# Two expert setups that end without SyncE's waits for base rows and weight halves

**Profile.** One profiled execution on the slowest core, in us unless ns is written; L12 is line 12 of the kernel. 1 busy time (PEld: TensorE's weight loads), 2 busy tenths in 40 slices (PEclk: granted clock), 3 DMA queues, 4 the chain that ended last, 5 costly groups with the idle time before them and its releaser, 6 DMA issues. The chain is left out here.

```text
span 978.3 us, 18613 instructions
## 1 busy us (share of the span) xinstructions
PE 724.6 (74%) x6846; PEld 523.7 (54%) x6847; DVE 647.4 (66%) x1350; ACT 641.1 (66%) x1217; POOL 345.1 (35%) x266
## 2 busy tenths in 40 slices
PE   2684661442597838999998559787995998999984
PEld 2552330221476424599998425332453576999984
DVE  3488989999598888755544376884139783545442
ACT  1568947999697858865554349565754753666763
POOL 6720820000000000357776344363003003677753
PEclk9797555555699667999999869756996998999998
DMA  6446770000121319624333256483006832333332
GB/s 193 138 86 190 212 227 10 8 17 0 52 97 50 118 57 312 203 47 64 57 56 47 42 220 227 146 301 131 2 2 239 304 114 65 43 58 60 52 49 25
DMA packets 61394, 105.67 MB, mean 108 GB/s; under 512 B 9705, under 2 KB 43196, under 8 KB 61068
## 3 DMA queue, kind: packets, MB, share of 16 engines
q1 hardware_dynamic: 44940, 88.21, 27.2%
q0 software_dynamic: 16384, 16.53, 10.9%
HBM read 76.84 MB, written 27.87 MB: 107 GB/s over the span
## 5 line engine op out<-in xcount | busy, mean ns | idle before, releaser
L2383 DVE COPY m_xgT<-m_px 128x768 f16<-128x768 f16 (+1 forms) x46 | 22.9, 497 | 121.4 <-PE m_px L2228 121.4
L2350 ACT ACTIVATE m_pu<-m_pu,m_b,m_unit 128x256 f32<-128x256 f32 (+1 forms) x138 | 63.9, 508 | 59.8 <-PE m_pu L2260 58.4
L1140 ACT ACTIVATE a_ex<-m_pieces,a_nb 128x256 bf16<-128x256 f16 x192 | 94.3, 497 | 5.4 <-DVE a_nb L1166 5.4
L2391 DVE SCALAR_TENSOR_TENSOR m_hT<-m_pu,m_unit,m_hT 128x512 f16<-128x512 f32 (+1 forms) x138 | 85.9, 663 | 16.2 <-ACT m_hT L2343 15.9
L977 PE MATMUL a_pp<-a_room 16*128 16x256 bf16 x240 | 56.1, 412 | 39.6 <-DVE m_pieces L1154 31.8
L2354 ACT ACTIVATE m_pu<-m_pu,m_unit 128x512 f32<-128x512 f32 (+1 forms) x69 | 41.2, 597 | 61.9 <-PE m_pu L2260 61.6
L2343 ACT ACTIVATE m_hT<-m_pu,m_unit 128x512 f16<-128x512 f32 (+1 forms) x138 | 81.5, 635 | 0.0
L2194 POOL DMA_INDIRECT m_xg<-xn_d,m_token x70 | 69.8, 998 | 31.8 <-issue 20.6
L2202 POOL DMA_INDIRECT out_h<-m_yo,m_token x39 | 62.1, 1593 | 41.9 <-DVE m_yo L2401 18.6
L2202 POOL DMA_INDIRECT h_d<-m_yo,m_token x39 | 62.1, 1591 | 37.1 <-DVE m_yo L2401 19.5
L2260 PE MATMUL m_pu<-m_xgT,m_w 128*128 128x256 f16 (+1 forms) x690 | 71.1, 263 | 1.3 <-DVE m_xgT L2383 1.3
(11 more groups left out here) (492 smaller groups left out, 1775.4 us busy)
## 6 DMA issues: line engine op xcount, KB each, us to landing
m_pieces<-in_m_w SPq DMA_DIRECT2D x11, 768.0 KB, 5.2
a_early_w<-in_m_w SPq DMA_DIRECT2D x10, 768.0 KB, 5.3
hv_raw<-in_m_w SPq DMA_DIRECT2D x8, 768.0 KB, 6.0
w1h_d<-hv_parts SPq DMA_DIRECT2D x8, 768.0 KB, 4.1
m_w<-w1h_d SPq DMA_DIRECT2D x8, 768.0 KB, 9.7
m_pieces<-in_m_w SPq DMA_DIRECT2D x8, 576.0 KB, 6.1
a_room<-in_m_w SPq DMA_DIRECT2D x8, 576.0 KB, 3.7
hv_raw<-in_m_w SPq DMA_DIRECT2D x8, 576.0 KB, 5.8
```

The source lines that it names most:

```text
L1140: last = act.activation(ex[:, n % 2, r], v16t[:, n, r, :], ACT.Exp, bias=nbt[:, n, r:r + 1], scale=scale, accum_out=sumst[:, n, r:r + 1])
L2350: act.activation(pu[:, u, n, q * w:(q + 1) * w], pu[:, u, n, q * w:(q + 1) * w], ACT.Relu, bias=b1[:, bass.ds(e * FC + 2 * n + q, 1)], sca ...
L2391: last = v.scalar_tensor_tensor(hT[:, u, 1, third], pu[:, u, n, 0:2 * w], unit[:, 1:2], hT[:, u, 0, third], ALU.mult, ALU.subtract)
```

**Starting point.**

| what | value |
|---|---|
| median of 3 runs | 980.3 us (979.98 to 981.95) |
| the profiled execution's own time | 980.29 us |
| its span in the profile | 978.3 us |
| TensorE products, busy | 724.6 us (74%) |
| VectorE, busy | 647.4 us (66%) |
| ScalarE, busy | 641.1 us (66%) |
| GpSimd, busy | 345.1 us (35%) |
| mean granted clock of TensorE | 0.814 of full speed |

**Reference program.**

```python
# layer 0 (rows of h are normalized to x first; h + result goes on)
logits = x @ router_w.T
weights, sel = jax.lax.top_k(softmax(logits), 2)
ys = gelu(x[tokens of the expert] @ w1[e]) @ w2[e]
out = zeros.at[token_idx].add(ys * gate)
# layer 1: relu, biases, and a shared expert for every token
shared = relu(x @ sW1.T + sb1) @ sW2.T + sb2
```

**Patch.** In both layers the end of SyncE's part of the setup keeps only its wait for the stored rows. The wait for the base rows stands in GpSimd's loop part, ahead of the first scatter. The wait for the weight halves (layer 1 alone) stands in TensorE's loop part, between the first tile's transposes and its first products.

```diff
@@ -1778,10 +1778,7 @@
                         for t in range(12, NT):
                             sp.wait_ge(sh.added, t + 1)
                             sp.dma_start(total_d[P * t:P * (t + 1)], c.h[:, t, :]).then_inc(based, 16)
-                    if layer:
-                        sp.wait_ge(ready, 16 * 2 * E)
                     sp.wait_ge(stored, 64)
-                    sp.wait_ge(based, 112 if layer else 64)
 
                 @block.tensor
                 def _(pe):
@@ -2196,6 +2193,8 @@
 
                     def add(m):
                         pool.wait_ge(out, m + 1)
+                        if m == 0:
+                            pool.wait_ge(based, 112 if layer else 64)
                         if m >= 1:
                             pool.wait_ge(stored[(m - 1) % 2], moved((m - 1) // 2, (m - 1) % 2))
                         for j, n in enumerate(columns(m)):
@@ -2316,6 +2315,8 @@
                         down(i, u, bounded(i, u))
 
                     turn_rows(0, 0)
+                    if layer:
+                        pe.wait_ge(ready, 16 * 2 * E)
                     up(0, 0, expert(0, 0))
                     turn_rows(0, 1)
                     step(0, 0)
```

**Effect.** Change in run time: -0.42%.

| | before | after |
|---|---|---|
| median of 9 runs each | 979.98 us (974.51 to 982.22) | 975.31 us (972.06 to 977.99) |
| ratio after to before, 95% interval | | 0.9958 (0.9939 to 0.9977) |
| profiled execution, its time and span | 980.29, 978.3 us | 975.68, 973.9 us |

The ratio is a gain of 0.42%, or 4.1 us of 979.98 us (2.3 to 6.0 us); the two medians lie 4.67 us apart, inside that interval.

What follows compares the result with a forecast made beforehand. The prediction took the last engine to arrive to bound each handover, and TensorE to pace nearly all that follows: wait 1.3 + products 2.4 + transposes 0.3 - ScalarE 0.4 = 3.6 us, giving 976.7 us, range 975.4 to 979.4.

Steps and rivals of the forecast that it cites:

- Layer 0 gives nothing: At layer 0's handover SyncE is not last, standing 11.3 us at the engines' meeting, so removing its waits gains nothing.
- The wait is worth 1.3 us: At layer 1's handover SyncE arrives last; without its wait for base rows, TensorE's idle time falls 1.3 us to 1.4 us.
- The added waits cost nothing: In layer 1's loop, weight halves lie ready and the first scatter comes some 16 us after the base rows: no cost.
- The clock stays up, for 2.7 us: At layer 1's loop start TensorE keeps full clock, saving 2.4 us in the first products and 0.3 us in the transposes.
- the prediction's likeliest case: TensorE's clock stays up at layer 1's handover: 3.6 us gained in all, 976.7 us.
- Less 0.4 us because ScalarE would set the pace: In layer 1's first tiles, with the clock up, ScalarE sets the pace and takes 0.4 us off the gain.
- If the clock falls, only 1.3 us remain: At layer 1's handover the clock falls all the same, leaving the wait's 1.3 us: 979.0 us; chance three in ten.
- The way to slower that the prediction named: Clock falls at layer 1's handover and twice more in TensorE's later idle times, 2.4 us each: 983.8 us; slower 0.04.

**Why the prediction was right in its sum, and where its steps missed.**

The prediction said 976.7 us, a gain of 3.6 us. Measured were 975.3 us and a ratio of 0.9958, a gain of 4.1 us (2.3 to 6.0 us). The 975.3 us lie just under the stated range of 975.4 to 979.4 us. The kernel before was also faster in these runs, at 979.98 us, than the 980.3 us that the sum started from; the ratio applied to 980.3 us gives 976.2 us. That the sum came so near is partly luck: the shorter wait and the clock gave about 2.7 us in the profiles, and the rest of the gain is not explained.

The main cause is layer 1's handover from its setup to its expert loop, in two parts. SyncE no longer holds up the meeting of the engines until the last base rows have landed: TensorE's idle time there fell from 2.71 us to 1.39 us in all three profiles of the changed kernel. And TensorE's clock, which fell to half ahead of or during layer 1's first thirty products in both profiles that keep the wait (5.86 and 5.11 us for the products), fell in two of the four profiles without it (5.00 and 5.05 us) and stayed up in the other two (3.45 us). With layer 1's wait for the base rows moved alone the kernel took 976.5 us against 979.0 us (ratio 0.9972, 0.9952 to 0.9991). With no wait moved and TensorE kept busy by ten useless products the ratio was 0.9959 (0.9937 to 0.9981), so the clock there counts too; but in the profile of that kernel the clock also stayed up among the last small tiles, and this may hold a part of its gain.

Eight profiles were taken. Two keep layer 1's wait for the base rows: the kernel before, and a kernel in which only the other waits were moved. Four move it: three of the changed kernel, and one with that wait moved alone. Two have useless products on TensorE, one of them in the kernel before and one in the changed kernel. What the handover saves is still there at the end: from the setup's last sum to the last scatter the two that keep the wait took 155.83 and 153.21 us, the two without it in which the clock fell 151.07 and 152.05 us, and the two in which it stayed up 150.53 and 149.40 us.

**Layer 0 gives nothing.** The prediction put this down to SyncE standing 11.3 us at layer 0's meeting. In the changed kernel it stands there 11.4 us, and the idle time ahead of layer 0's transposes is 1.00 us as before. With layer 0's wait and the wait for the weight halves moved alone the ratio was 0.9988 (0.9965 to 1.001): no gain is shown, and a part of up to 0.35% is not ruled out by the times. The traces show no wait that could give one.

**The wait is worth 1.3 us.** Right: 2.71 us of idle time less 1.39 us. The added waits cost nothing that shows: the gap between the transposes and the first products is 0.65 us before and 0.66 us after, and the first scatter starts 1.02 us after its result begins to be computed, before and after.

**The clock stays up, for 2.7 us.** This is the step that missed as it was put. It was argued from layer 0, where an idle time of 1.00 us left the clock up, and given seven in ten. Layer 1's clock fell in two of the three profiles of the changed kernel and stayed up in the third, and it stayed up with layer 1's wait moved alone, always with 1.39 to 1.44 us of idle time. Layer 0 itself is no safe example: in one of the eight profiles its clock fell too, and its thirty products took 5.11 us instead of 3.45 us. The prediction also took the loss before from one trace, 5.86 us for the products; in the profile with only the other waits moved they took 5.11 us, behind an idle time of 2.70 us. So the term is a mean over executions. The two profiles in which the clock stayed up are also those whose setup ended earliest, with a last sum at 813.91 and 814.61 us against 816.88 to 817.53 us where it fell; no run shows whether this is more than chance. Against 3.45 us at full clock, and with 0.31 us for the transposes in the kernel before, the loss was 2.72 and 1.66 us in the two profiles that keep the wait, 2.2 us in the mean; in the four without it, it was 1.55, 1.60, 0 and 0 us, 0.8 us in the mean. An estimate from these six profiles is a gain of 1.4 us, where the prediction's likeliest case had 2.7 us.

**Less 0.4 us because ScalarE would set the pace.** Mis-sized: up to the first scatter it is zero. From the setup's last sum to the first scatter the kernel before took 19.00 us, and the changed kernel 14.98 us where the clock stayed up. That is 4.02 us; the idle time (1.32 us), the transposes (0.30 us) and the products (2.41 us) make 4.03 us with nothing taken off.

**If the clock falls, only 1.3 us remain.** By the first profile of either kernel 2.46 us remained, since the products took 5.00 and not 5.86 us. Against the profile with only the other waits moved (17.96 us from the last sum to the first scatter, products of 5.11 us) the second profile of the changed kernel with its 16.58 us gained 1.38 us. Both kernels with the wait in place saw the clock fall, but at different moments: ahead of the transposes in the kernel before (0.80 us for them), behind them in the other (0.49 us). The way to slower that the prediction named, two further falls of the clock in later idle times, did not show: in all three profiles of the changed kernel the clock stood at 1.00 from 840 to 920 us, and among the last small tiles it fell for 3 to 4 us, as in the kernel before.

Wait and clock make about 2.7 us in the mean, inside the measured 2.3 to 6.0 us. The other 1.4 us of the measured mean stay open. From the first to the last scatter the two profiles with the wait took 136.83 and 135.25 us, the four without it 134.42 to 135.49 us, 1.1 us less in the mean; but the ranges overlap, and one scatter that held up the next for 6.20 us in the profile of the kernel before, where the changed kernel had 4.48 us, accounts for most of the 2.3 us between their first profiles.

The Trainium skill, page "TensorE: Matmul & The Clock Gate", part 1, describes a gate with two levels that follows how busy TensorE has lately been. The traces agree: the clock stands at 1.00 or at 0.50, and a value between them, such as the 0.94 of 823 to 825 us in the changed kernel's first profile, is the mean of a stretch that holds a change. The same part says that the gate's observation runs freely and does not start with the kernel, so that the moment of a change shifts; no run here shows the gate's own phase, but equal idle times with unlike outcomes (1.39 us, and products of 5.05 and of 3.45 us) are what this would give.

**What to carry to other kernels.**

Look for the engine that arrives last where engines meet, and let it wait where the data is used: the wait of 1.3 us for a landing cost 1.3 us here, and in layer 0, where SyncE stood 11 us anyway, the same edit gave nothing that shows. Price TensorE's clock behind an idle time as a mean over several profiles and not from one, since one kernel showed 5.05 and 3.45 us for the same thirty products. Where TensorE must stand idle ahead of dense work, a few useless products may hold the clock up: it stood at 1.00 at this handover in both profiles that had them, and four of them beside the moved wait brought the ratio to the kernel before to 0.9933 (0.9909 to 0.9956).

**What the runs showed of the hardware that was not expected.**

TensorE's clock fell to half (1.2 of 2.4 GHz) behind an idle time of only 1.39 us, six transposes of 0.49 us together and another gap of 0.66 us, in two of four profiles with such a handover, and once in layer 0 behind an idle time of 1.00 us, transposes of 0.49 us and a gap of 0.83 us. Among the last small tiles it fell at gaps of 2.06 to 2.27 us in six profiles and stayed up at gaps of 2.06 and 2.20 us in the two with useless products.

Code that no edit touches moved by nearly as much as the change is worth: the last sum of layer 1's setup began between 813.91 and 817.53 us in the six profiles without useless products, 3.62 us apart, and 2.97 us apart in two executions of one and the same kernel, where the change gave 4.1 us. Single executions can therefore order the two kernels wrongly: one of the changed kernel took 976.13 us where the one of the kernel before beside it took 975.14 us.
